# TensorE's filler parted over the intervals of an attention stream by a budget of ScalarE's time

## The diff under test

The stream's filler is no longer shared out by windows. A loop over all intervals has a budget of time: 1.995 us for two exponentials, plus what ScalarE has beside them in that interval, less 0.64 us for the scores; what is left over is carried, up to 0.5 us. Steps at 0.2155 us each, and 0.1 us at each change between kinds of group, are taken from it. A `pv` group is taken up as soon as its window's interval has come and the group under way is done, then its `z` group; else the next projection group, FFN group or output group. Before, the filler groups of a window all stood behind its `z` and ended with the window; now a group may reach over into the next window, whose `pv` then begins behind it. The FFN may begin some 14 intervals behind the last `b`, the output projection 10 behind the last `d`. The order of the tiles of the projections changes: tiles of the first four heads that need queries alone (2 groups) alternate with tiles of the second four heads that need keys and values (4 groups), and for the third and fourth such tiles of 4 groups alternate with tiles that need all three (6 groups). The weights of the second group of heads are loaded when the tenth tile of the first stage is normed, ahead of the stream. What follows from the new order in numbering, semaphore values and releases is adapted.

```diff
--- before.py
+++ after.py
@@ -52,6 +52,9 @@
 LAG = 6


+STEP, SWITCH, SCORES, EXPS = 0.2155, 0.1, 0.64, 1.995
+
+
 class Plan:


@@ -83,21 +86,22 @@

     def fill(self):

+        order = [x for k in range(1, NTO) for x in ((0, k), (1, NTO - 1 + k))]
+        order += [(1, NT - 1)] + [(1, t) for t in range(NTO)]
+        order += [(pg, t) for pg in (2, 3) for k in range(NTO) for t in (NTO + k, k)]
         prep = []
-        for t in range(1, NTO):
-            s = self.add_load(0, t)
-            j = self.add_job(0, t, 1, s)
-            prep += [("h", j, 0), ("h", j, 1)]
-        for pg in range(1, NPG):
-            for t in range(NT):
-                s = self.add_load(pg, t)
-                k = self.add_job(pg, t, 0, s)
-                vn = NT * pg + t
-                prep += [("h", k, 0), ("h", k, 1), ("v", vn, 0, s)]
-                if t < NTO:
-                    q = self.add_job(pg, t, 1, s)
-                    prep += [("h", q, 0), ("h", q, 1)]
+        vn = NT
+        for pg, t in order:
+            s = self.add_load(pg, t)
+            if pg:
+                j = self.add_job(pg, t, 0, s)
+                prep += [("h", j, 0), ("h", j, 1), ("v", vn, 0, s)]
+            if t < NTO:
+                j = self.add_job(pg, t, 1, s)
+                prep += [("h", j, 0), ("h", j, 1)]
+            if pg:
                 prep.append(("v", vn, 1, s))
+                vn += 1
         ffn = []
         for ft in range(NTO):
             n0 = NHC * ft
@@ -108,58 +112,59 @@
                 ffn += [("u", n0 + n), ("u", n0 + n + 1)]
             for m in range(NC * ft, NC * (ft + 1)):
                 ffn += [("d", m, 0), ("d", m, 1), ("d", m, 2)]
-        outs = {}
+        outs = []
         for qt in range(NQT - 1):
-            w0 = 4 * (NQT * (NPAIR - 1) + qt) + 5
-            per = 2 if qt < NQT - 2 else 3
-            for oo in range(NC):
-                outs.setdefault(w0 + oo // per, []).append(("o", qt, oo))
-        end = 4 * NQT * (NPAIR - 1) + 3
+            first = 8 * (4 * (NQT * (NPAIR - 1) + qt) + 5) + LAG
+            outs += [(first, ("o", qt, oo)) for oo in range(NC)]
         self.at = {}
+        extra = [0.0] * (NL + 8)
         due = []
-        start = None
-        for v in range(-1, NB):
-            mine = []
-            while prep and len(mine) < 4 and sum(x[0] == "h" for x in mine + prep[:1]) < 4:
-                mine.append(prep.pop(0))
-            if not prep and not mine and not due and start is None:
-                start = v + 1
-            if start is not None and start <= v < end:
-                done = (v - start) * NFG // (end - start)
-                mine = ffn[done:(v + 1 - start) * NFG // (end - start)]
-            mine += outs.get(v, [])
-            self.part(v, mine, due)
-
-    def part(self, v, groups, due):
-
-        i0 = 8 * v + LAG
-        steps = []
-        if v >= 0:
-            steps = [(("pv", v), k, 16) for k in range(16)] + [(("z", v), k, 8) for k in range(8)]
-        for s in groups:
-            steps += [(s, k, 8) for k in range(8)]
-        total, k = len(steps), 0
-        for r in range(8):
-            i = i0 + r
-            upto = total * (r + 1) // 8
-            if v < 0:
-                upto = 0 if r < 4 else total * (r - 3) // 4
-            elif r < 4:
-                upto = max(upto, 6 * (r + 1))
-            else:
-                upto = max(upto, 24 + (total - 24) * (r - 3) // 4 if total < 48 else upto)
-            while k < upto:
-                s, n, of = steps[k]
-                self.pe[i].append((s, n))
-                if n == of - 1:
-                    self.at[s] = i
+        group, k, of = None, 0, 0
+        v, z = 0, False
+        kind, room, ready = None, 0.0, 0
+        for i in range(NL):
+
+            room = min(room, 0.5) + EXPS + extra[i] - SCORES if i < NI else 1000.0
+            while room > 0.5 * STEP:
+                if group is None:
+                    if v < NB and i >= 8 * v + LAG:
+                        group, of = ("z" if z else "pv", v), 8 if z else 16
+                        v, z = (v + 1, False) if z else (v, True)
+                    elif prep and i >= 2:
+                        group, of = prep.pop(0), 8
+                        ready = i + 10
+                    elif not prep and ffn and not due and (i >= ready or len(ffn) < NFG):
+                        group, of = ffn.pop(0), 8
+                    elif not ffn and outs and i >= max(ready, outs[0][0]):
+                        group, of = outs.pop(0)[1], 8
+                    else:
+                        break
+                    k = 0
+                    now = group[0] if group[0] in ("pv", "z") else "f"
+                    room -= SWITCH if now != kind else 0.0
+                    kind = now
+                self.pe[i].append((group, k))
+                room -= STEP
+                k += 1
+                if k == of:
+                    self.at[group] = i
+                    s, group = group, None
                     if s[0] == "h" and s[2]:
                         due.append((i + 3, ("b", s[1])))
-                k += 1
-            if v >= 0 and due and due[0][0] <= i:
+                    elif s[0] == "g" and s[1] % 2:
+                        extra[i + 2] += 0.95
+                    elif s[0] == "d" and s[2] == 2:
+                        extra[i + 2] += 0.52
+                        ready = i + 10
+            if due and due[0][0] <= i:
                 s = due.pop(0)[1]
                 self.pe[i] += [(s, 0), (s, 1)]
                 self.at[s] = i
+                room -= 2 * STEP
+                extra[i + 3] += 0.52
+                extra[i + 4] += 0.52
+                ready = i + 14
+        assert not prep and not ffn and not outs and not due and v == NB and group is None
...
             sy[i].append(("ob", qt))
         for k in range(2 * NHC + NC):
             self.pool[8 * (4 + k)].append(("cv", k))
-        self.pool[8].append(("wq", 1))
-        self.pool[self.at[self.last_of_load[NT + NTO - 2]] + 1].append(("wq", 2))
-        self.pool[self.at[self.last_of_load[NT + NTO - 2 + NT]] + 1].append(("wq", 3))
+        self.pool[0].insert(0, ("wq", 1))
+        self.pool[self.at[self.last_of_pg[0]] + 1].append(("wq", 2))
+        self.pool[self.at[self.last_of_pg[1]] + 1].append(("wq", 3))
         self.pool[8 * 80].append(("wpc",))

...
                     if s[0] == "wq":
                         pg = s[1]
-                        if pg == 2:
-                            gp.wait_ge(p_f, ev(plan.last_of_load[NT + NTO - 2]))
-                        elif pg == 3:
-                            gp.wait_ge(p_f, ev(plan.last_of_load[NT + NTO - 2 + NT]))
+                        if pg == 1:
+
+                            gp.wait_ge(v_ln, 10)
+                        else:
+                            gp.wait_ge(p_f, ev(plan.last_of_pg[pg - 2]))
                         load_w(pg)
...
```

More of the change, by code:

```diff
@@ L186, in number @@
         self.left = last
-        self.last_of_load = {}
+        self.last_of_load, self.last_of_pg, self.v_of = {}, {}, {}
         for s in self.event:
[L189 to L192, removed]
+            if s[0] in ("h", "v"):
+                n = self.jobs[s[1]][3] if s[0] == "h" else s[3]
+                self.last_of_load[n] = s
+                self.last_of_pg[self.loads[n][0]] = s
+                if s[0] == "v":
+                    self.v_of[s[1]] = n
         self.last_job_of_load, self.job_no = {}, {}
@@ L292, in loads_on_sync @@
                     if qt:
-                        j = NT + 1 + qt - 1
+                        j = self.job_no[(0, qt, 1)]
                         sy[self.done[("re", j, 1)] + 2].append(("qb", 0, qt))
@@ L615, in _ @@
                         _, P, c4 = s
-                        stored(sy, plan.job_no[(P // 2, 4 * c4 + 3, 0)] + 1)
+                        stored(sy, 1 + max(plan.job_no[(P // 2, 4 * c4 + t, 0)] for t in range(4)))
                         sy.wait_ge(p_s, NCH * (NQT * P - 1) + 16 * c4 + 16)
@@ L738, in _ @@
                     elif s[0] == "vs":
-                        pg, t = divmod(s[1], NT)
-                        gp.wait_ge(v_f, ev(("v", s[1], 1, NT + NTO - 1 + s[1] - NT)))
+                        n = plan.v_of[s[1]]
+                        pg, t = loads[n]
+                        gp.wait_ge(v_f, ev(("v", s[1], 1, n)))
                         gp.dma_start(
@@ L890, in group @@
                 if s[0] in ("h", "v"):
-                    pg, t, kind, n = jobs[s[1]] if s[0] == "h" else (s[1] // NT, 0, 0, s[3])
+                    pg, t, kind, n = jobs[s[1]] if s[0] == "h" else loads[s[3]] + (0, s[3])
                     if k == 0:
```

## The program it belongs to

```python
xn = _layernorm(x)
# attention: q and k are rms-normed per head and turned by rope
qkv = einsum('bnc,cd->bnd', xn, w_qkv)          # w_qkv: 1024 x 3072
logits = einsum('bqhd,bkhd->bhqk', q, k)        # q scaled by 64 ** -0.5
attn = softmax(logits)
s = einsum('bhqk,bkhd->bqhd', attn, v) @ w_proj + b_proj
# FFN: weights int * 1/127, hidden width 3072
h = silu(xn @ wg.T) * (xn @ wu.T)
g = silu(h @ wd.T)
out = x + s * g
```

## Baseline

| what | before |
|---|---|
| median of 3 runs | 4851.24 us |
| the profiled execution, its time and its span | 4851.21 us, 4849.5 us |
| TensorE busy | 4597.5 us (95%), 33728 matmuls |
| ScalarE busy | 4605.0 us (95%) |
| VectorE busy, GpSimd busy | 2338.2 us (48%), 402.7 us (8%) |
| exponentials of the stream (L1061) | 4096, busy 4217.6 us, 116.2 us idle ahead of them, 94.0 us of that ended by the scores |
| ScalarE's other work from 500 us on | L1085 (tanh) 105.9 us, L1092 (tanh) 43.9 us, L1073 (exp) 43.7 us, L1068 (log) 42.7 us |
| scores (L844) waiting for the exponentials | 98.2 us |
| granted TensorE clock, mean of each core | 0.983 to 0.985 |

### Its profile

How to read it: one execution, slowest core, us unless ns; L and a number is a source line. 1 busy time by engine, 2 the same in 40 slices (tenths; PEclk the granted TensorE clock), 3 DMA queues, 4 the chain that set the end, 5 groups by cost and what they waited for, 6 DMA issues and landing times.

```text
span 4849.5 us, 101667 instructions; the slowest of 8 cores (4832.0 to 4849.5 us)
## 1 busy us (share of the span) xinstructions
PE 4597.5 (95%) x33728; PEld 1715.9 (35%) x33728; DVE 2338.2 (48%) x3198; ACT 4605.0 (95%) x4649; POOL 402.7 (8%) x533
## 2 busy tenths in 40 slices
PE   5769999999999999999999999999999999998998
PEld 2423344344343333333333333333333333332333
DVE  6967776767765333433333333333333333333334
ACT  6869999999999999999999999999999999999997
POOL 0002222222221000000000000000000000000000
PEclk8989999999999999999999999999999999999999
DMA  7764344443454232222223122232123212133222
GB/s 215 268 197 141 99 128 134 138 121 116 118 139 128 80 82 73 77 81 71 59 66 105 59 67 68 72 91 67 59 70 101 60 61 66 49 99 121 107 103 96
DMA packets 149842, 491.36 MB, mean 101 GB/s; under 512 B 23824, under 2 KB 40592, under 8 KB 132656
## 3 DMA queue, kind: packets, MB, share of 16 engines
q1 hardware_dynamic: 126048, 392.96, 25.9%
q0 software_dynamic: 23312, 91.91, 6.9%
HBM read 419.90 MB, written 113.12 MB: 110 GB/s over the span
## 4 chain that ended last, share of the span: by engine, by line
PE 77%; issue 7%; ACT 7%; DVE 7%; DMA 2%; DVEq 0%; SPq 0%; ACTq 0%; POOLq 0%
PE psc L844 20%; PE pf L862 15%; PE pf L906 14%; PE pf L878 9%; PE pf L914 7%; ACT ring L1061 6%; PE pf L768 6%; PE pf L785 3%; DVE ph L1209 1%; DVE ring L1200 1%; DMA v_scr<-ph 1%; ACT ph L1085 1%; PE pf L778 1%; DVE ph L1158 0%; DVE ph L1174 0%
## 5 line engine op out<-in xcount | busy, mean ns | idle before, releaser
L1061 ACT ACTIVATE ring<-psc,cbias 128x1024 bf16<-128x1024 f32 x4096 | 4217.6, 1198 | 116.2 <-PE psc L847 94.0
L844 PE MATMUL psc<-qb,kb 64*128 64x512 bf16 x4096 | 1296.3, 383 | 101.2 <-ACT ring L1061 98.2
L847 PE MATMUL psc<-qb,kb 64*128 64x512 bf16 x4096 | 1305.9, 385 | 0.0
L862 PE MATMUL pf<-ring,vb 128*64 128x512 bf16 x4096 | 1037.6, 386 | 9.3 <-DVE ph L1248 9.2
L864 PE MATMUL pf<-ring,vb 128*64 128x512 bf16 x4096 | 1038.9, 387 | 0.0
L906 PE MATMUL pf<-ph 128*128 128x512 bf16 x3072 | 749.0, 381 | 0.2
L844 PEld LDWEIGHTS psc<-qb,kb 64*128 64x128 bf16 x4096 | 288.8, 93 | 1070.9 <-issue 1041.5
L862 PEld LDWEIGHTS pf<-ring,vb 128*64 128x64 bf16 x4096 | 394.2, 110 | 531.4 <-issue 283.7
L878 PE MATMUL pf<-ring,onesz 128*32 128x512 bf16 x8192 | 537.5, 383 | 6.9 <-DVE ph L1257 6.5
L1312 DVE TENSOR_TENSOR pvs<-pf,pvs 128x512 f32<-128x512 f32 x192 | 132.6, 691 | 713.5 <-PE pf L864 713.5
L906 PEld LDWEIGHTS pf<-ph 128*128 128x128 bf16 x3072 | 260.3, 98 | 421.9 <-issue 175.4
(11 more groups left out here) (97 smaller groups left out, 3388.9 us busy)
## 6 DMA issues: line engine op xcount, KB each, us to landing
ph<-xn_scr SPq DMA_DIRECT2D x63, 1024.0 KB, 5.8
ph<-wg_bf SPq DMA_DIRECT2D x192, 256.0 KB, 2.6
ph<-wu_bf SPq DMA_DIRECT2D x192, 256.0 KB, 2.6
ph<-wd_bf SPq DMA_DIRECT2D x64, 768.0 KB, 4.2
ph<-cs_t SPq DMA_DIRECT2D x71, 512.0 KB, 7.7
ring<-x_t SPq DMA_DIRECT2D x15, 2048.0 KB, 12.3
xn_scr<-ph SPq DMA_DIRECT2D x16, 1024.0 KB, 4.9
kb<-kt_scr SPq DMA_DIRECT2D x128, 128.0 KB, 3.5
```

Of the source, the lines that this page charges most:

```text
L844: te.matmul(sbank(b), kb[0:64, c * 128:(c + 1) * 128], qb[0:64, qt * TT:(qt + 1) * TT], start=True, stop=True, tile_position=(0, 0))
L847: te.matmul(sbank(b + 1), kb[64:128, c * 128:(c + 1) * 128], qb[64:128, qt * TT:(qt + 1) * TT], start=True, stop=True, tile_position=(64, ...
L862: te.matmul(out[0:64, :], vb[:, c * 128:c * 128 + 64], pr[:, 0:512], start=first, stop=last, tile_position=(0, 0))
L1061: sc.activation(out=slot(g), in_=psc[:, 512 * b:512 * b + 1024], func=AF.Exp, bias=cbias[:, 0:1], scale=1.0).then_inc(a_exp, 1)
```

## Forecast, written ahead of the run

The prediction took ScalarE's floor of 4290 us and TensorE's of about 4350 us as bounds; with jitter and waits it expected about 4370 us instead of about 4485, so 4851 less 115 gave 4736 us, between 4670 and 4812 us.

## Measured

New time over old: 0.9962, so close to no change.

The changed kernel took 4835.48 us (median of 7 runs; the four at the full clock took 4832.5 to 4835.5 us), the kernel before 4849.1 to 4858.2 us in its four. The ratio to the kernel before is 0.9962, with a 95% interval of 0.9945 to 0.9979: faster by 0.4%, some 16 to 18 us. The forecast was 115 us.

A forecast was written before the change was run, and what follows sets the result against it.

The forecast's parts named there:

- ScalarE is the limit only at the end, and its floor is about 4290 us: Attention stretch: TensorE limits until the last 400 us, then ScalarE; exponentials' 4076 us plus partly overlapping other work give 4290 us.
- TensorE's floor lies close by, at about 4350 us: Attention stretch: TensorE's time per interval, 2.14 us in the FFN, about 2.27 in projections, 1.7 behind, sums to about 4350 us.
- Steps leave the projections and the FFN and fill the idle end: With filler limited per interval, TensorE steps move from projections and FFN to behind the FFN, where TensorE is busy 184 of 200 us.
- The two engines jitter against each other and the waits stay, so about 4370 us for the stream: Attention stretch: jitter and the waits where a pair of heads changes leave about 4370 us of about 4485, saving 115 us.
- The way to the slower side: Ring slots come free late behind filler, ScalarE waits 0.5 us in 256 windows; with a late load 4870 us; slower: 0.09.

## Looking back

### Why the prediction was wrong

The forecast was 4736 us, 115 us less; measured were 4835.5 us, 16 less. The direction was right, the size by a factor of seven too large.

- *ScalarE is the limit only at the end, and its floor is about 4290 us.* The floor is right, the first half is not. In the traces of both kernels an exponential starts 0.996 us behind the one before, 0.52 us later still where a logarithm, a short exponential or a short tanh stands between, 0.95 us later where a wide tanh does; 4096 exponentials, 158, 64 and 96 of the others are 4286 us. By the same costs ScalarE needs 2539 of the 2628 us of the FFN stretch before, and the row of 1800 to 2000 us before has it busy 198.04 us, more than TensorE's 197.22.
- *TensorE's floor lies close by, at about 4350 us.* Wrong as a floor: I took TensorE's pace in a stage for its need. By the costs in the change's own budget (13390 steps, 767 changes of kind, 2048 intervals) it needs about 4270 us. With one step in eight of the projections and the FFN left out the changed kernel still took 4810.5 us; the FFN stretch fell from 2592 to 2588 us. What was read as TensorE's need before was largely unevenness: the budget alone, on the same order of tiles, brought the FFN stretch from 2624 to 2592 us.
- *Steps leave the projections and the FFN and fill the idle end.* Right, by a count of both plans: the first 512 intervals have 3455 steps instead of 3688, the 1216 of the FFN stretch 7938 instead of 8000, the last 256 have 1545 instead of 1318. The three middle stretches gained 59 us. The end, though, did not take its steps for nothing: it became 19 us longer.
- *The two engines jitter against each other and the waits stay, so about 4370 us for the stream.* This step failed: it leaves 84 us above ScalarE's 4286. From the first exponential's start to the last's the stream took 4497 us before and 4475 us after, so 189 us above it, against 211 before. The old waits did not simply stay, new ones came. Counting only gaps of over 1 us ahead of ScalarE's exponentials, a core had 10 with 31 us in all before and 36 with 100 us after (medians). Most of the new ones come from three places, each a short chain: VectorE late to read out a PSUM bank (where TensorE writes its sums), so TensorE without its bank, so ScalarE without scores. With two of the three mended (a second store buffer for keys and queries, and the sums over squares put later) a core has 13 with 44 us.

The main cause of the small gain is thus that the change brings new waits that give most of the gain back. The budget alone is worth 48 us (4883.2 us with the new order of tiles and the early load of weights but the filler by windows, 4835.5 us with all). The order and the load cost 32 us (4851 to 4883 us): they bring the queries of one tile and the keys of the next so close that VectorE waits for the store of the first in the only buffer, up to 7.6 us at a time after the change, 13.8 us with the order alone; the stores concerned took 7.5 and 12.9 us beside loads of 512 to 1536 KB where others took 2.6. With a second such buffer the changed kernel took 4819.4 us. The largest part are the sums over squares, groups of two matmuls that norm the keys and queries. Put into the stream soon after their PSUM bank was filled, they cost TensorE 29 us of waits in 900 us of projections (3.6 before); with the second buffer and these sums put late into a group it took 4784 to 4806 us, the projections' stretch 849 us instead of 868. Output groups back to back outran their two store buffers; with four it took 4828.2 us. The load of the second group's weights costs about 8 us ahead of the stream; moved behind the first stage it cost as much there.

By the stretches that is 17 us for the stores of keys and queries, 8 for those of outputs, some 30 for the sums over squares and 8 for the load, 63 of the 99 us that were missing, if they add up; only the first and third were run together (4784 to 4806 us). What remains stands mainly in the FFN, whose stretch took 2588 to 2593 us in every kernel with the pacing, against 2541 us by ScalarE's own costs (2432 exponentials, 92 wide tanh and 61 short instructions). Some 17 us of those 50 are 8 waits of the wide tanh for VectorE's product of the one before, 3.4 us at most; the remainder is spread over many short gaps and stays open.

The way to the slower side, ring slots that come free late because filler runs ahead of the denominators, was not seen: ScalarE's waits for them from 500 us on sum to 2.5 us.

The lower clock is a companion. After TensorE had stood for 8.98 us, from 377.9 to 386.9 us, its granted clock was 0.50 until 390.9 us (1.2 instead of 2.4 GHz). Between 300 and 4800 us a core had 72 us of such stretches before and 113 us after (medians), and the window from 330 to 460 us stood at 0.88 instead of 0.97. The Trainium skill, page "TensorE: Matmul & The Clock Gate", section "What's actually happening" of part 1, has the clock follow how busy the array was of late; the trace agrees. It belongs to the price of a long wait and is contained in the stretches above.

### What to carry to other kernels

When two engines are both within a few per cent of full, evening out their loads pays only what the in-order engine between them allows. Look, ahead of the change, for its single buffers and for how long their stores take when a large load stands beside them (7.5 to 12.9 us here instead of 2.6), and for how soon the fullest engine runs dry (here 0.65 us after TensorE stopped). An engine's pace in a stage is not its need; take work away from it, or count its steps, before calling it the limit. A new schedule should say not only how much work stands in each interval but how soon after its bank's or buffer's last use each group comes.

### What the runs showed that I had not expected

The order of tiles that the pacing uses makes the old schedule slower by 0.7% (ratio 1.0068), chiefly through single waits of up to 13.8 us for stores that take 2.6 us alone and took 7.5 to 12.9 us beside loads. One step in eight of TensorE's filler is worth 25 us of 4835 (4810.5 us), and leaves its busy time in the FFN at 197 of 200 us. And the placing of 79 groups of two matmuls, under 1% of TensorE's work, is worth more than that: 4819 us against 4784 to 4806 us.
